# Placing and loading the local layers' buffers inside the long convolution's operand

### What is the reference?

```python
# layer 1: a long convolution (1024 taps) between two projections ...
v = v * x1
y = irfft(rfft(v, n=2*l) * rfft(k, n=2*l), n=2*l)[..., :l]
v = y + v * filt_bias
x = x + ga * ((v * x0).T @ w_out + b_out)
# ... then two local layers (DEPTH = 2) on a layernorm of x
h = _layernorm(x) * (1 + cb) + sb
for l in range(2):
    s = shift_token(h)                        # second half of the channels one token back
    q, k, v = split(s @ wqkv[l])              # 8 heads of 64, l2norm, scale, rotary tables
    h = h + local_attention(q, k, v) @ wo[l]  # windows of 128, own and previous, masked
    s = layernorm(shift_token(h)) * lg[l] + lb[l]
    a, g = split(s @ w1[l] + b1[l])
    h = h + (a * gelu(g)) @ w2[l] + b2[l]
x = x + gb * h
```

### What was edited?

One array, `arena`, is made for the whole rest of the program. `R` is a view of all of it, and the local layers' buffers (activations, tables, masks, both layers' attention weights, one set of feed-forward weights used by both layers) are views of parts of it. Their loads therefore need not wait for the end of `conv_out`: GpSimd clears and SyncE requests them in the block of `conv_out`, behind the two loads of `y_dram`. The three masking operations of VectorE stand in `conv_out`, between the last z and the first addition to X. `conv_out`'s own weights are requested at the end of `long_conv`'s SyncE program. The loads of the feed-forward weights, and of the second layer's attention weights, are requested in the block of `attn1` in place of that of `ln4` and `ln5`. In `ln3` no engine's program waits for a load but VectorE's, after the normalization.

```diff
@@ -150,14 +151,35 @@
         return self.nc.alloc_semaphore(name=name)
+def in_stack(core, st):
+
+    return lambda name, shape: st.enter_context(core.nc.sbuf_tensor(name, shape, F32))
+
+
+class Arena:
+
+
+    def __init__(self, core, st, width):
+        self.all = st.enter_context(core.nc.sbuf_tensor("arena", [P, width], F32))
+        self.width, self.end = width, 0
+
+    def place(self, name, shape):
+        n = math.prod(shape[1:])
+        at, self.end = self.end, self.end + n
+        assert self.end <= self.width, name
+        flat = self.all[0:shape[0], at:at + n]
+        axes = "abc"[:len(shape) - 1]
+        return flat.rearrange(f"p ({' '.join(axes)}) -> p {' '.join(axes)}", **dict(zip(axes[1:], shape[2:]))) if len(axes) > 1 else flat
+
+
 class Weights:
-    def __init__(self, core, stack, tag, arrays):
+    def __init__(self, core, place, tag, arrays):
         self.loaded = core.sem(tag + "loaded")
         self.buf, self.moves = {}, []
         for name, shape, sources in arrays:
-            buf = stack.enter_context(core.nc.sbuf_tensor(tag + name, shape, F32))
+            buf = place(tag + name, shape)
             self.buf[name] = buf
             self.moves += [(buf[index], src) for index, src in sources]
         self.all = 16 * len(self.moves)
...
@@ -1658,7 +1680,14 @@
                         op.then_inc(rr2_s, 1)
-def long_conv(core, R, strips):
+def conv_out_weights(core, st):
+    io = core.io
+    return Weights(core, in_stack(core, st), "co_", [
+        ("wo", [P, DC, D], [(WHOLE, by_chunk(io["h_wout"]))]), ("bo", [P, DC], [(WHOLE, io["h_bout"])]),
+        ("fb", [P, DC], [(WHOLE, io["h_fb"])])])
+
+
+def long_conv(core, R, strips, ahead):
...
@@ -1680,6 +1709,7 @@
                 for g in range(STRIPS, strips.n):
                     sp.wait_ge(group_done, g - STRIPS + 1)
                     strips.load(sp, g)
+                ahead.start(sp)
             @block.vector
             def _(dve):
...
@@ -1747,16 +1778,18 @@
             @block.sync
             def _(sp):
-                sp.dma_start(wo[:], io["h_wout"].rearrange("(k p) o -> p k o", p=P)).then_inc(w_in, 16)
-                sp.dma_start(bo[:], io["h_bout"]).then_inc(w_in, 16)
-                sp.dma_start(fb[:], io["h_fb"]).then_inc(w_in, 16)
                 for u in range(CONV.n):
                     src = core.y_dram.rearrange("(c p) t -> p c t", p=P)[:, :, u * T:(u + 1) * T]
                     sp.dma_start(yc[u][:], src).then_inc(y_in[u], 16)
+                local.load(sp)
+
+            @block.gpsimd
+            def _(pool):
+                local.clear(pool)
             @block.vector
             def _(dve):
-                dve.wait_ge(w_in, 48)
+                dve.wait_ge(W.loaded, W.all)
                 nc.vector.tensor_tensor(gbo[:], core.mod[:, 1, GA], bo[:], ALU.mult).then_inc(gbo_s, 1)
                 for u in range(CONV.n):
                     dve.wait_ge(y_in[u], 16)
...
@@ -1766,13 +1799,14 @@
                     op.then_inc(z_s, 1)
                     dve.wait_ge(z_s, 2 * u + 1)
                     nc.vector.tensor_tensor(z[u][:], z[u][:], X0[:, :, at_kept(u)], ALU.mult).then_inc(z_s, 1)
+                local.mask(dve)
                 for u in range(CONV.n):
                     dve.wait_ge(o_sb, u + 1)
                     nc.vector.tensor_tensor(X[:, :, CONV.at(u)], X[:, :, CONV.at(u)], y[u][:], ALU.add).then_inc(x_done, 1)
             @block.tensor
             def _(pe):
-                pe.wait_ge(w_in, 48)
+                pe.wait_ge(W.loaded, W.all)
                 for u in range(CONV.n):
                     pe.wait_ge(z_s, 2 * (u + 1))
                     for c in range(DC):
...
@@ -1933,6 +1967,10 @@
             return slice(prj.tokens.start - LOC0, prj.tokens.stop - LOC0)
         with nc.Block() as block:
+
+            @block.sync
+            def _(sp):
+                sync_work(sp)
             @block.tensor
             def _(pe):
...
@@ -2191,11 +2229,18 @@
                 dve.wait_ge(edge_s, 1)
-def ffn1_weights(core, st, layer):
+def ffn1_weights(core, place):
     io = core.io
-    return Weights(core, st, f"f1{layer}_", [
+    buffers = {}
+
+    def shared(name, shape):
+        if name[3:] not in buffers:
+            buffers[name[3:]] = place(name[3:], shape)
+        return buffers[name[3:]]
+
+    return [Weights(core, shared, f"f1{layer}_", [
         ("w1", [P, DC, 2 * HID], [(WHOLE, by_chunk(io["l_w1"][layer]))]), ("w2", [P, HC, D], [(WHOLE, io["l_w2"][layer])]),
-        ("b1", [P, 2, HC], [(WHOLE, io["l_b1"][layer])]), ("b2", [P, DC], [(WHOLE, io["l_b2"][layer])])])
+        ("b1", [P, 2, HC], [(WHOLE, io["l_b1"][layer])]), ("b2", [P, DC], [(WHOLE, io["l_b2"][layer])])]) for layer in range(DEPTH)]
 def ffn1(core, layer, Y, H, W, zero_edge):
...
@@ -2342,71 +2387,86 @@
                     dve.wait_ge(edge_s, 1)
-def local_layers(core):
-    nc, io, mod = core.nc, core.io, core.mod
-    zeroed, tab_in, pad_in, masked, edge_s = (core.sem("ll_" + n) for n in "zeroed tab_in pad_in masked edge".split())
-    with ExitStack() as st:
-        sb = lambda n, sh, d=F32: st.enter_context(nc.sbuf_tensor(n, sh, d))
-        Y, Z = sb("Y", [P, DC, 1 + LT]), sb("Z", [P, DC, 1 + LT])
-        lgb = sb("lgb", [P, DEPTH, 2, DC])
-        tab = sb("tab", [P, 4, LT])
-        pads = sb("pads", [P, LT])
-        not_self = sb("not_self", [P, P])
-        masks = sb("masks", [P, NW, 2 * P], BF16)
-        edge = sb("ll_edge_keep", [P, SPLIT])
-        attn_w = [attn1_weights(core, st, layer) for layer in range(DEPTH)]
...
-        def load(sp):
-            sp.dma_start(pads[:], io["local_pads"].broadcast_to([P, LT])).then_inc(pad_in, 16)
-            sp.dma_start(edge[:], io["edge"]).then_inc(tab_in, 16)
-            sp.dma_start(lgb[:], io["l_ln"]).then_inc(tab_in, 16)
-            attn_w[0].start(sp)
-            sp.dma_start(tab[:], io["tables"].rearrange("a p t -> p a t")).then_inc(tab_in, 16)
-            sp.wait_ge(tab_in, 48)
...
-        def prepare(dve):
-            dve.wait_ge(tab_in, 48)
-            zero_edge(Y).then_inc(edge_s, 1)
-            dve.wait_ge(pad_in, 16)
-            dve.wait_ge(zeroed, 2)
...
-            dve.wait_ge(edge_s, 1)
+class Local:
+    def __init__(self, core, arena):
+        sb = arena.place
+        self.core = core
+        self.zeroed, self.tab_in, self.pad_in, self.lgb_in, self.masked, self.edge_s = (
+            core.sem("ll_" + n) for n in "zeroed tab_in pad_in lgb_in masked edge".split())
+        self.Y, self.Z = sb("Y", [P, DC, 1 + LT]), sb("Z", [P, DC, 1 + LT])
+        self.lgb = sb("lgb", [P, DEPTH, 2, DC])
+        self.tab = sb("tab", [P, 4, LT])
+        self.pads = sb("pads", [P, LT])
+        self.not_self = sb("not_self", [P, P])
+        self.masks = sb("masks", [P, NW, P]).bitcast(BF16)
+        self.edge = sb("ll_edge_keep", [P, SPLIT])
+        self.attn_w = [attn1_weights(core, sb, layer) for layer in range(DEPTH)]
+        self.ffn_w = ffn1_weights(core, sb)
+    def load(self, sp):
+        io = self.core.io
+        sp.dma_start(self.pads[:], io["local_pads"].broadcast_to([P, LT])).then_inc(self.pad_in, 16)
+        self.attn_w[0].start(sp)
+        sp.dma_start(self.tab[:], io["tables"].rearrange("a p t -> p a t")).then_inc(self.tab_in, 16)
+        sp.dma_start(self.edge[:], io["edge"]).then_inc(self.tab_in, 16)
+        sp.dma_start(self.lgb[:], io["l_ln"]).then_inc(self.lgb_in, 16)
+    def clear(self, pool):
+        nc = self.core.nc
+        nc.gpsimd.memset(self.Y[:, :, 0:1], 0.0)
+        nc.gpsimd.memset(self.Z[:], 0.0).then_inc(self.zeroed, 1)
+        nc.gpsimd.tensor_scalar(self.not_self[:], self.core.ident[:], -1.0, 1.0, ALU.mult, ALU.add).then_inc(self.zeroed, 1)
+        pool.wait_ge(self.zeroed, 2)
+    def mask(self, dve):
+        nc, core, masks = self.core.nc, self.core, self.masks
+        dve.wait_ge(self.pad_in, 16)
+        dve.wait_ge(self.zeroed, 2)
+        windows = lambda ap: ap.unsqueeze(1).broadcast_to([P, NW - 1, P])
+        for k in (BELOW, ABOVE):
+            nc.vector.tensor_tensor(masks[:, 1:, k * P:(k + 1) * P], windows(core.mask[:, k]),
+                                    self.pads[:, k * P:(NW - 1 + k) * P].rearrange("p (w t) -> p w t", t=P), ALU.max).then_inc(self.masked, 1)
+        dve.wait_ge(self.masked, 2)
+        own = masks[:, 1:, P:2 * P]
+        nc.vector.tensor_tensor(own, own, windows(self.not_self[:]), ALU.mult).then_inc(self.masked, 1)
+        dve.wait_ge(self.masked, 3)
+    def zero_edge(self, buf):
+        x = buf[:, :, EDGE:EDGE + 1]
+        return self.core.nc.vector.tensor_scalar(x, x, self.edge[:, EDGE_K:EDGE_K + 1], None, ALU.mult)
+    def prepare(self, dve):
+        dve.wait_ge(self.tab_in, 32)
+        self.zero_edge(self.Y).then_inc(self.edge_s, 1)
+        dve.wait_ge(self.lgb_in, 16)
+        dve.wait_ge(self.edge_s, 1)
+    def run(self):
+        core, Y, Z, lgb = self.core, self.Y, self.Z, self.lgb
```

(74 more changed lines are left out.)

### What does the profiler show before the change?

The page is one execution under the profiler, slowest core; times in us unless marked ns, Lnnn a source line. Parts: engine busy times, 40 slices in busy tenths (PEclk is TensorE's granted clock), DMA queues, the critical chain, the costliest instruction groups (busy, mean ns, idle before and its releaser), DMA issues. The chain is left out here.

```text
span 1739.7 us, 31643 instructions; the slowest of 8 cores (1710.5 to 1739.7 us)
## 1 busy us (share of the span) xinstructions
PE 1491.8 (86%) x13148; PEld 1051.2 (60%) x13148; DVE 952.7 (55%) x1920; ACT 661.4 (38%) x1267; POOL 30.3 (2%) x98
## 2 busy tenths in 40 slices
PE   6744999999999966999999999887883899688987
PEld 2632444444444353899988999755881455575547
DVE  5444788887878325944449444475113464456436
ACT  3410666665666713211101111266331354424443
POOL 2100000000000000000000000000000000000000
PEclk9865899998999968999999999998996798899788
DMA  5342012111120021212102211020884000300010
GB/s 174 109 163 66 24 42 58 49 47 45 51 52 17 8 90 36 67 61 61 55 26 77 61 49 48 20 57 2 208 203 125 0 1 1 103 0 1 1 51 16
DMA packets 86723, 101.16 MB, mean 58 GB/s; under 512 B 13552, under 2 KB 70288, under 8 KB 84915
## 3 DMA queue, kind: packets, MB, share of 16 engines
q1 hardware_dynamic: 81756, 97.39, 19.5%
q10 hardware_dynamic: 4856, 2.27, 0.5%
HBM read 85.75 MB, written 13.20 MB: 57 GB/s over the span
## 5 line engine op out<-in xcount | busy, mean ns | idle before, releaser
L1029 DVE TENSOR_REDUCE a0s_mx<-PS 128x1 f32<-128x512 f32 (+3 forms) x688 | 350.4, 564 | 102.7 <-PE PS L1084 95.8
L1059 ACT ACTIVATE a0s_PT<-PS 128x1024 f32<-128x1024 f32 (+1 forms) x208 | 201.4, 993 | 144.4 <-PE PS L1107 140.2
L1084 PE MATMUL PS<-a0s_KS,a0s_QS 49*128 49x512 f32 (+3 forms) x688 | 220.3, 437 | 24.3 <-PEq L650 22.1
L1123 PE MATMUL PS<-a0s_PT,a0s_VU 128*17 128x384 f32 (+3 forms) x1856 | 194.6, 435 | 0.6 <-ACT a0s_PT L1059 0.6
L1107 PE MATMUL PS<-a0s_QS,a0s_KS 51*128 51x512 f32 (+3 forms) x640 | 165.6, 424 | 27.1 <-DMA a0s_QS<-a0s_mrow 25.2
L1084 PEld LDWEIGHTS PS<-a0s_KS,a0s_QS 49*128 49x128 f32 x688 | 117.2, 203 | 95.1 <-DVE a0s_mx L1029 56.1
L1364 PE MATMUL PS<-f_B,f_w_hi 128*128 128x424 f32 x384 | 138.5, 361 | 22.3 <-DVE f_B L529 13.9
L1405 ACT ACTIVATE f_tmp<-PS,f_sh 128x424 f32<-128x424 f32 x64 | 39.3, 615 | 258.6 <-PE PS L1366 258.6
L1365 PE MATMUL PS<-f_B,f_w_hi 128*128 128x424 f32 x384 | 137.2, 357 | 0.0
L1366 PE MATMUL PS<-f_B,f_w_lo 128*128 128x424 f32 x384 | 137.1, 357 | 0.0
L1365 PE MATMUL PS<-f_A,f_w_hi 128*128 128x424 f32 x320 | 113.4, 354 | 0.0
(11 more groups left out here) (257 smaller groups left out, 2427.1 us busy)
## 6 DMA issues: line engine op xcount, KB each, us to landing
strip<-kpad SPq DMA_DIRECT2D x32, 600.0 KB, 6.3
f_raw<-in_h SPq DMA_DIRECT2D x32, 512.0 KB, 3.5
qk_parts<-a0p_parts SPq DMA_DIRECT2D x16, 512.0 KB, 4.7
a0s_QS<-qk_parts SPq DMA_DIRECT2D x30, 256.0 KB
a0s_KS<-qk_parts SPq DMA_DIRECT2D x90, 64.0 KB
f_raw<-in_w SPq DMA_DIRECT2D x16, 256.0 KB, 2.7
a0s_QS<-qk_parts SPq DMA_DIRECT2D x30, 128.0 KB
a_wqkv<-in_wqkv SPq DMA_DIRECT2D x2, 1536.0 KB
```

Source lines behind the costliest of these rows:

```text
L1029: nc.vector.tensor_reduce(mx[h % 2][:, q, 2 * j + half:2 * j + half + 1], ps[:, 0:width(q, j, half)], AX_X, ALU.max).then_inc(p1_read, 1)
L1059: nc.scalar.activation(pt[:, :, lo:(qc + 1) * T0], PS[:, at:at + 2, lo - qc * T0:T0], ACT.Exp).then_inc(exp_done, 1)
L1084: nc.tensor.matmul(ps[:, 0:w], QS[h % RING][tile(half, STK), q * P:(q + 1) * P], KS[h % RING][tile(half, STK), j * T0:j * T0 + w], start=n ...
L1123: mm = nc.tensor.matmul(PS[32 * g:32 * g + HD0 + 1, OB, i0 * P:T0], VU[h % RING][:, kt], probs[:, g, i0:], start=(kt == 0), stop=(kt >= ends),
```

### What were the times without the change?

| what | value |
| --- | --- |
| time, three runs | 1745.54, 1754.04, 1758.21 us (median 1754.04) |
| profiled execution | 1741.44 us, span 1739.7 us on its slowest core |
| spans of the eight cores | 1710.5 to 1739.7 us |
| granted TensorE clock of the cores | 0.905 to 0.919 |
| busy share of that core: PE, DVE, ACT, POOL | 86%, 55%, 38%, 2% |
| DMA | 101.16 MB, mean 58 GB/s |

### Did it help?

The kernel now needs 0.58% less time.

The changed kernel took 1742.2 us (median of 20 runs, 1732.66 to 1781.89) and the kernel before 1754.34 us (median of 20, 1736.62 to 1828.13). The ratio is 0.9942 with a 95% interval of 0.9917 to 0.9966: 0.58% less, 10.2 us (6.0 to 14.6). Both medians are taken over all runs; the ratio leaves out the runs in which one half of the chip ran at a lower clock.

What follows compares the result with a forecast made beforehand. The prediction took the kernel as a chain of stages whose engines meet at each block's end, so only what ends last counts. Savings of 1.4 + 9.9 + 1.5 = 12.8 us, all on the path, gave 1740 us, range 1730 to 1751.

Steps and rivals of the forecast that it cites:

- within 1%: Whole kernel: the changed time lies within 1% of the time before, chance 0.79.
- That only what ends last in a block counts, so that the masks cost nothing in `conv_out`: conv_out: the masks' 2.4 us fit into VectorE's 4.62 us idle ahead of the first addition to X, if pads have landed.
- Taking three weight loads from ahead of y's, 1.4 us: conv_out: without three small weight loads ahead, y is requested at 1307.44 in place of 1308.85, 1.4 us less.
- the rival that the prediction named: conv_out: y lands with the loads queued behind it, 15 us or more later; kernel about 1757 us, no separate chance given.
- Earlier attention, 9.9 us: Behind ln3: loads requested about 17 us earlier, so attention starts near 1337.8 in place of 1347.7, 9.9 us less.
- bound by its bytes: Behind ln3: the loads, requested from 1325.69 and landed at 1344.64, take 19 us because of their bytes.
- The first feed-forward net, 1.5 us: First feed-forward net: the casts' 0.99 us weight wait and SyncE's late last request go, together about 1.5 us.
- A shorter gap may give back a few us more, or nothing: TensorE's matmuls after the gap ahead of attention, at half clock: a shorter gap saves a few us more, or nothing.

### Why was the prediction right?

The forecast was 1740 us, with the sum of 12.8 us saved, the range 1730 to 1751 us and "within 1%" as the likeliest. The measured time is 1742.2 us, 0.58% (0.34 to 0.83%) less than before. The time and the side were right; three terms were not, and that the number was hit is in part luck. The waits taken away came to 8.4 us in place of 12.8, and attention gave 8.3 us back, for which the forecast had a few us of gain, or nothing.

**The main cause** is that the 4 MB of tables, pads and attention weights no longer stand between the layernorm and the first attention. In the kernel before VectorE waited for them and then built the masks, and attention started 19.1 us after the layernorm's start (mean of 24 traced cores); in the changed kernel it starts after 12.2 us. With these loads and the masks alone put back behind the layernorm, and everything else as changed, the stretch took 19.7 us and the kernel's ratio to the one before was 1.0001 (0.9975 to 1.0028): the gain in the slowest core's time hangs on this part. In the mean of the eight cores it hangs on it less. With the loads and masks put back that mean was still 3.7 us below the kernel before (1728.9 to 1732.6 us). On the same chip, with these loads early and only the feed-forward ones back beside the layernorms, it was 1726.7, so 2.2 us less again. The traces of these two kernels give 1.4 us: 7.5 us of waits gone, 5.2 given back in attention, and 0.9 lost in the other stages. Of the 3.7 us, `conv_out` explains 1.6; where the rest comes from is open.

**That only what ends last in a block counts, so that the masks cost nothing in `conv_out`**: held. The masks fit into VectorE's idle time in `conv_out`, 2.28 us of it left on the slowest core, and the addition behind them still waited for ScalarE.

**Taking three weight loads from ahead of y's, 1.4 us**: with nothing queued behind y, `conv_out` was 1.6 us shorter (18.2 to 16.6 us). With the 4 MB behind it it was 1.1 us shorter (17.1). So the rival that the prediction named, that y would share the engines with what is queued behind it, exists, but costs 0.5 us (eight traced cores against 32, the masks and the clearing included) and not 15; on one core in 32 y took 7.4 us from request to use where 3.1 to 5.2 is usual. The Trainium skill, page "DMA: Bandwidth & Descriptors", section "Queues, rings and completion order", says that each DMA engine takes descriptors in the order of its ring, but that DMAs issued by one engine need not complete in the order of their issue. The small price agrees with the first half; no run here shows the second.

**Earlier attention, 9.9 us**: the mechanism was right and the size was not. It was read from one core, the slowest of the profiled execution, whose stretch from the layernorm to attention was 22.0 us; over the cores it is 17.0 to 22.6, mean 19.1. So the term is 6.9 us for a typical core. The wait for a 4 MB load differs from core to core, and the profile shows a core that waited long. That this load is "bound by its bytes" holds there for its second half only; the rate was far lower in the first 8 us, while SyncE still issued requests. Windows of that core (start and end in us, busy us and instructions of PE, PEld, DVE, ACT, POOL, granted clock, DMA share, GB/s):

```profile
1325.70:1329.70 4.00, 3.96 (x7) 2.17 (x8) 1.02 (x2) 1.79 (x2) 1.68 (x3) 0.57 0.35 66
1329.70:1333.70 4.00, 3.40 (x10) 1.35 (x8) 1.48 (x3) 2.17 (x4) 0.00 (x0) 1.00 0.66 149
1333.70:1337.70 4.00, 0.10 (x1) 0.00 (x0) 3.25 (x8) 1.10 (x2) 0.00 (x0) 0.85 0.98 307
1337.70:1341.70 4.00, 0.00 (x0) 0.00 (x0) 0.00 (x0) 0.00 (x0) 0.00 (x0) 0.50 1.07 374
```

Requested early, the loads had ended 16.4 us after y's request on the slowest core of the changed kernel, well ahead of their use, as forecast.

**The first feed-forward net, 1.5 us**: this term came out at a quarter. The layernorm and net took 52.7 us on that core and 51.7 on average, and 51.3 in the changed kernel: 0.35 us. With the requests put back beside the layernorms it took 51.6, 0.3 us more. Both the 0.99 us wait and the late last request stood on few cores: in the kernel before five of 24 had them and took 52.3 to 53.0 us, the other 19 took 51.3 to 51.6.

**"A shorter gap may give back a few us more, or nothing"**: the sign was wrong, and this step failed most. The two attention stages, whose instructions are the same, took 288.2 us together where they took 279.8 before, since TensorE stayed at half clock for 78.6 us in them in place of 58.6; over all 88 traced cores of all kernels the two stages grow by 0.42 us for every us at half clock (correlation 0.999). In the first 50 us of attention, right behind the gap, it was 15.1 us in place of 12.7, so the shorter gap did not pay there either. Seven executions show it, with no overlap (278.8 to 280.4 against 285.8 to 292.2 us as means of eight cores). In every one the granted clock falls to half some 100 us into the first attention stage, where TensorE had been busy 8.7 of 10 us; on some cores it is back within 15 us, on others TensorE goes on for 40 us at half clock though it is busy for all of that time, which costs 11 us. The requests beside attention do not cause it: without them the sum was still 286.1 us. Later starts bring shorter stages: with 5.2 us of useless VectorE work put ahead of attention the sums were 277.5 and 283.4 us, with 60.4 us at half clock, and in neither of two comparisons was the mean of the cores more than 0.5 us above that of the changed kernel, where pure cost would have made it 5; the slowest core's median was 0.8 and 2.0 us above. What it is in the start that decides was not found; a start 17.1 us behind the layernorm's gave all of 142.6 to 157.5 us. The Trainium skill, page "TensorE: Matmul & The Clock Gate", Part 1, says that the gate's observation runs freely and does not begin with the kernel, and that activity lifts the half clock. The first agrees with one program's stages taking different times on the cores of one execution. The second does not hold of these stretches: 10.00 us busy of 10.00 at 0.50, three windows on end.

**How the parts give the time**: of the waits 8.4 us are gone per core (1.1 + 6.9 + 0.35) and 8.3 come back in attention, so from `conv_out` on the traces leave nearly nothing in the mean of the cores. The timed runs have the mean of the cores lower by 8.8 us (5 runs used, against 11 of before) and by 4.9 us (11 against 19). Part of the difference may lie ahead of `conv_out`, which began at 1306.4 us in four executions of the changed kernel and at 1309.5 in three of the one before, a difference smaller than the 8 us that executions of one kernel differ by; that this is more than chance is not shown. So 5 to 9 us of the mean's gain are open, of which these 3 us may be a part. The slowest core gains more than the mean: it lay 12.5 to 13.1 us above the mean of its execution in the changed kernel and 13.7 to 15.4 in the kernel before. The wait that was taken away ran from 17.0 to 22.6 us across cores and now runs from 11.8 to 12.3; that this narrows the slowest core's distance is argued, not shown. For it speaks that with the loads put back the distance was 16.9 us and with them early, on the same chip, 14.1. Against it speaks the kernel with the useless work: its stretch ran from 16.9 to 17.3 us only, and its slowest core lay 14.5 and 15.5 us above the mean.

### What carries over to other kernels?

A buffer that has its last reader in one stage can take the next stage's loads, and where a layernorm or a projection lies between, a load of up to 19 us, as here, can leave the path; it is worth what the mean core waits, so read the wait on all cores before putting a number to it. When a gap ahead of matmul-bound work is closed, compare the length of that work too, stage by stage and over several executions: here unchanged stages gave back 8.3 us of the 8.4 taken away. A single profiled execution, whose times were 1741.4 before and 1743.3 us after, would have told that nothing was won.

### What did the hardware show that was not expected?

Stages of identical instructions have a few sharp lengths: the second attention stage 129.3, 133.8, 138.0 or 141.7 us, the first mostly 146.2, 147.1, 148.5, 152.9, 153.8 or 157.4. They go together: in the changed kernel every core whose first stage took 157.3 us or more had 129.3 us in the second (10 of 10); in the kernel before two of three did.

TensorE can stay at half clock under full load for 40 us (10.00 us busy of 10.00 in four windows on end, clock 0.50 to 0.51), and then return to full clock with no pause in its work (4.90 us busy of the 4.90 that follow, clock 0.54, and 1.00 behind them).

With 4 MB queued behind two loads of 384 KB on the same queue, the stage that waits for those took some 0.5 us longer in the mean (17.1 to 16.6 us), while the core moved up to 363 GB/s.
